# Routed experts of a mixture layer: the transposes move from TensorE to VectorE, and rows are gathered four tiles ahead

## The edit

The rows and `g` are transposed by VectorE in blocks of 32 x 32, straight into `xT` and `hT`, which get two buffers each: 16 instructions for `g` (each 32 partitions x 6 x 32 elements) and 16 for the rows (each 32 x 2 x 32). `pX`, `pT`, the identity and the copies out of them are gone. `g` is laid out in six columns of 128, of which 114 are used. The weighing moves from VectorE to ScalarE. Rows are gathered four tiles ahead instead of three. TensorE's order for one tile is now `pH` of n, `pV` of n, `pD` of n - 1; the loops are unrolled by two.

```diff
--- before.py
+++ after.py
@@ -33,7 +33,7 @@
 NE, TOPK = 8, 4
 NTE = NT
 NTILES = TOPK * NT + NE - 1
-NLIST = NTILES + 2
+NLIST = NTILES + 3
 class Signal:
@@ -1898,7 +1898,12 @@
-    HH = HF // 2
+    HH = NHT * HT // 2
+    QR = P // 32
     with ExitStack() as ctx:
         sb, ps = sbufs(nc, ctx), psums(nc, ctx)
@@ -1909,22 +1914,19 @@
             return signals[-1]
         slots = sb("slots", [P, NE * NTE + 1, 2])
-        ident5 = sb("ident5", [P, P])
         gidx = sb("gidx", [P, 1], I32)
         sidx = sb("sidx", [P, 1], I32)
         wcol = sb("wcol", [P, 1])
         zero5, step5, step6 = sb("zero5", [P, 1]), sb("step5", [P, 1]), sb("step6", [P, 1])
         xs = sb("xs", [P, D])
-        xT = sb("xT5", [P, KC, P])
+        xT = sb("xT5", [P, 2, KC, P])
         sl = sb("sl5", [P, 2, HH])
-        g = sb("g5", [P, NHT * HT])
-        hT = sb("hT5", [HT, NHT, P])
+        g = sb("g5", [P, NHT, P])
+        hT = sb("hT5", [P, 2, NHT, P])
         y = sb("y5", [P, D])
         pH = ps("pH5", [P, 2, 512])
         pV = ps("pV5", [P, 2, 512])
-        pT = ps("pT5", [P, 2, 512])
-        pX = ps("pX5", [P, 512])
         pD = ps("pD5", [P, 512])
         g_in, s_in, w_col = sig("g_in"), sig("s_in"), sig("w_col")
@@ -1932,7 +1934,7 @@
         adding = Signal(nc, sems, "p5_adding", 16, first=0)
         added = sig("added")
         moved, carried, xt_p, xt, silu, hidden, up_h, down = [signal.onward(rises) for signal, rises in before]
-        up_v, ht_p, ht_a, ht_v, scaled = sig("up_v"), sig("ht_p"), sig("ht_a"), sig("ht_v"), sig("scaled")
+        up_v, turned, scaled = sig("up_v"), sig("turned"), sig("scaled")
         done = sig("done")
         block = ctx.enter_context(nc.Block())
@@ -1950,16 +1952,12 @@
         def _(pool):
             start(pool, signals)
             pool.memset(zero5[:], 0.0).then_inc(consts.sem, 1)
-            pool.memset(ident5[:], 0.0).then_inc(consts.sem, 1)
             pool.memset(g[:], 0.0).then_inc(consts.sem, 1)
-            pool.wait_ge(consts.sem, consts.count(3))
-            pool.affine_select(out=ident5[:], in_=ident5[:], compare_op=ALU.not_equal, fill=1.0, base=0,
-                               pattern=[[-1, P]], channel_multiplier=1).then_inc(consts.sem, 1)
-            pool.wait_ge(consts.sem, consts.count(4))
+            pool.wait_ge(consts.sem, consts.count(2))
             def gather(n):
                 wait(pool, n, g_in, 1)
-                wait(pool, n, xt_p, 0)
+                wait(pool, n, xt, 0)
                 wait(pool, n, moved, 0)
                 pool.tensor_tensor(out=step5[:], in0=zero5[:], in1=zero5[:], op=ALU.add).then_inc(moved.sem, 1)
                 pool.indirect_dma_start(out=xs[:], out_offset=None, in_=xn_d, in_offset=bass.IndirectOffsetOnAxis(ap=gidx[:], axis=0)).then_inc(gathered.sem, 16)
@@ -1978,76 +1976,57 @@
             gather(0)
             gather(1)
             gather(2)
+            gather(3)
             with pool.Fori(0, NTILES - 1) as it:
-                gather(it + 3)
+                gather(it + 4)
                 add(it)
             add(NTILES - 1)
-            pool.wait_ge(gathered.sem, 16 * (NTILES + 2))
+            pool.wait_ge(gathered.sem, 16 * (NTILES + 3))
             pool.sem_inc(done.sem, 1)
         @block.tensor
         def _(pe):
             mm = nc.tensor.matmul
-            pe.wait_ge(consts.sem, consts.count(4))
             pe.wait_ge(w_in.sem, w_in.count(16 * 2 * B))
-            def rows_T(n):
-                pe.wait_ge(gathered.sem, n * 16 + 16)
-                wait(pe, n, xt, 0)
-                for c in range(KC):
-                    last = pe.transpose(pX[:, c * P:(c + 1) * P], xs[:, c * P:(c + 1) * P], ident5[:])
-                last.then_inc(xt_p.sem, 1)
-
-            def up(n, e, m, bank, signal):
+            def up(n, e, m, bank, b, signal):
                 for i in range(2):
                     for c in range(KC):
-                        last = mm(bank[:, i, 0:HH], xT[:, c, :], W12[:, DS(e, 1), c, m, i * HH:(i + 1) * HH].rearrange("p o n -> p (o n)"),
+                        last = mm(bank[:, i, 0:HH], xT[:, b, c, :], W12[:, DS(e, 1), c, m, i * HH:(i + 1) * HH].rearrange("p o n -> p (o n)"),
                                   start=(c == 0), stop=(c == KC - 1))
                 last.then_inc(signal.sem, 1)
-            def hidden_T(n):
-                wait(pe, n, hidden, 1)
-                wait(pe, n, ht_a, 0)
-                wait(pe, n, ht_v, 0)
-                for t in range(NHT):
-                    last = pe.transpose(pT[0:HT, t // 4, t % 4 * P:(t % 4 + 1) * P], g[:, t * HT:(t + 1) * HT], ident5[:])
-                last.then_inc(ht_p.sem, 1)
-
-            def down_of(n, e):
-                wait(pe, n, ht_a, 1)
-                wait(pe, n, ht_v, 1)
+            def down_of(n, e, b):
+                wait(pe, n, turned, 1)
                 wait(pe, n, scaled, 0)
                 for t in range(NHT):
-                    last = mm(pD[:, 0:D], hT[:, t, :], W3[:, DS(e, 1), t, :].rearrange("p o n -> p (o n)"), start=(t == 0), stop=(t == NHT - 1))
+                    last = mm(pD[:, 0:D], hT[0:HT, b, t, :], W3[:, DS(e, 1), t, :].rearrange("p o n -> p (o n)"), start=(t == 0), stop=(t == NHT - 1))
                 last.then_inc(down.sem, 1)
             def expert_of(n):
                 return pe.value_load(expert[0:1, DS(n, 1)], min_val=0, max_val=NE - 1)
-            def step(n, last):
+            def step(n, last, b):
                 e = expert_of(n)
                 wait(pe, n, xt, 1)
                 wait(pe, n, silu, 0)
-                up(n, e, 0, pH, up_h)
+                up(n, e, 0, pH, 1 - b, up_h)
+                wait(pe, n, hidden, 0)
+                up(n, e, 1, pV, 1 - b, up_v)
                 if last is not None:
-                    e_last = expert_of(last)
-                    hidden_T(last)
-                rows_T(n + 1)
-                up(n, e, 1, pV, up_v)
-                if last is not None:
-                    down_of(last, e_last)
-
-            rows_T(0)
-            step(0, None)
-            with pe.Fori(0, NTILES - 1) as it:
-                step(it + 1, it)
-            hidden_T(NTILES - 1)
-            down_of(NTILES - 1, expert_of(NTILES - 1))
+                    down_of(last, expert_of(last), b)
+            step(0, None, 1)
+            with pe.Fori(0, (NTILES - 1) // 2) as it:
+                for b in range(2):
+                    step(it * 2 + (b + 1), it * 2 + b, b)
+            down_of(NTILES - 1, expert_of(NTILES - 1), 0)
         @block.vector
         def _(dve):
             dve.wait_ge(loaded.sem, loaded.count(16 * 2))
-            dve.wait_ge(consts.sem, consts.count(4))
+            dve.wait_ge(consts.sem, consts.count(2))
             def tile_of(n):
                 return dve.value_load(tile[0:1, DS(n, 1)], min_val=0, max_val=NE * NTE)
@@ -2068,60 +2047,73 @@
             def hidden_of(n):
                 wait(dve, n, up_v, 1)
                 wait(dve, n, silu, 1)
-                wait(dve, n, ht_p, 0)
-                dve.tensor_tensor(g[:, 0:HF].rearrange("p (i n) -> p i n", i=2), sl[:], pV[:, :, 0:HH], ALU.mult).then_inc(hidden.sem, 1)
-
-            def features(n):
-                wait(dve, n, ht_p, 1)
-                wait(dve, n, down, 0)
-                dve.tensor_copy(hT[:, 4:NHT, :], pT[0:HT, 1, 0:(NHT - 4) * P].rearrange("p (t n) -> p t n", n=P)).then_inc(ht_v.sem, 1)
-
-            def weighed(n):
-                wait(dve, n, down, 1)
-                wait(dve, n, w_col, 1)
-                wait(dve, n, added, 0)
-                dve.tensor_scalar(y[:], pD[:, 0:D], wcol[:, 0:1], None, ALU.mult).then_inc(scaled.sem, 1)
+                wait(dve, n, turned, 0)
+                dve.tensor_tensor(g[:, :, 0:HT].rearrange("p (i t) n -> p i t n", i=2), sl[:].rearrange("p i (t n) -> p i t n", n=HT),
+                                  pV[:, :, 0:HH].rearrange("p i (t n) -> p i t n", n=HT), ALU.mult).then_inc(hidden.sem, 1)
+            def turn_rows(n, b, free):
+                dve.wait_ge(gathered.sem, n * 16 + 16)
+                if free:
+                    wait(dve, n - 1, up_v, 0)
+                for q in range(QR):
+                    for j in range(QR):
+                        last = dve.transpose(xT[32 * j:32 * (j + 1), b, :, 32 * q:32 * (q + 1)],
+                                             xs[32 * q:32 * (q + 1), :].rearrange("p (c n) -> p c n", c=KC)[:, :, 32 * j:32 * (j + 1)])
+                last.then_inc(xt.sem, 1)
+            def turn(n, b, quarters, free):
+                wait(dve, n, hidden, 1)
+                if free:
+                    wait(dve, n - 1, down, 0)
+                for q in quarters:
+                    for j in range(QR):
+                        last = dve.transpose(hT[32 * j:32 * (j + 1), b, :, 32 * q:32 * (q + 1)], g[32 * q:32 * (q + 1), :, 32 * j:32 * (j + 1)])
+                if quarters[-1] == QR - 1:
+                    last.then_inc(turned.sem, 1)
```

(49 more changed lines are left out.)

## The program it belongs to

```python
def _swiglu(u, w1, w2, w3):
    h = jnp.einsum('...d,hd->...h', u, w1)
    v = jnp.einsum('...d,hd->...h', u, w2)
    return jnp.einsum('...h,dh->...d', jax.nn.sigmoid(h) * h * v, w3)
...
out = _swiglu(x, Ws1, Ws2, Ws3)
h1 = jnp.einsum('bsd,ehd->ebsh', x, W1)
h2 = jnp.einsum('bsd,ehd->ebsh', x, W2)
eo = jnp.einsum('ebsh,edh->ebsd', jax.nn.sigmoid(h1) * h1 * h2, W3)
out = out + jnp.einsum('ebsd,bse->bsd', eo, weights)
```

## The kernel as it stood

| | before |
|---|---|
| time, median of 3 runs | 2894.53 us (2890.65 to 2911.34) |
| profiled execution, its own time | 2911.45 us |
| its span | 2909.7 us |
| its mean granted clock of TensorE | 0.917 |
| busy over the span: TensorE matmul / VectorE / ScalarE / GpSimd | 88% / 47% / 31% / 41% |
| busy from 1900 to 2300 us, in the routed part: the same four | 400.00 / 110.88 / 80.78 / 148.26 us |

### One profiled run, no edit

How to read it: one execution, slowest core, us unless ns; L and a number is a source line. 1 busy time by engine, 2 the same in 40 slices (tenths; PEclk the granted TensorE clock), 3 DMA queues, 4 the chain that set the end, 5 groups by cost and what they waited for, 6 DMA issues and landing times. The chain is left out here.

```text
span 2909.7 us, 83473 instructions
## 1 busy us (share of the span) xinstructions
PE 2549.0 (88%) x28894; PEld 2016.6 (69%) x28895; DVE 1372.2 (47%) x3807; ACT 887.7 (31%) x2092; POOL 1181.2 (41%) x1210
## 2 busy tenths in 40 slices
PE   5887764988888888889699997999999999999996
PEld 3555544777767777767578885777777777777774
DVE  3676566766666657665445553222222222222221
ACT  2555431434334334443322331222222222222221
POOL 4455442534444445344234443333333333333332
PEclk8999875988888889897799998999999999999998
DMA  2334337545354545454533331122111111111113
GB/s 49 115 120 130 90 95 136 108 97 117 83 107 101 109 94 113 93 122 83 125 110 96 111 116 53 33 32 32 32 32 32 32 32 32 32 32 32 32 32 81
DMA packets 435403, 225.95 MB, mean 78 GB/s; under 512 B 284955, under 2 KB 417520, under 8 KB 433090
## 3 DMA queue, kind: packets, MB, share of 16 engines
q1 hardware_dynamic: 399618, 180.35, 24.9%
q0 software_dynamic: 35584, 42.43, 9.4%
HBM read 138.94 MB, written 87.95 MB: 78 GB/s over the span
## 5 line engine op out<-in xcount | busy, mean ns | idle before, releaser
L2021 PE MATMUL pD<-W,hT 114*128 x1620 | 374.3, 381 | 6.4 <-DVE hT L2077 6.4
L2021 PEld LDWEIGHTS pD<-W,hT 114*128 114x128 f32 x1620 | 309.5, 191 | 68.1 <-issue 6.7
L2004 PE MATMUL pH<-W,xT 128*128 x1080 | 333.6, 451 | 1.3 <-ACT xT L2104 1.3
L2004 PE MATMUL pV<-W,xT 128*128 x1080 | 332.1, 450 | 0.0
L1446 ACT ACTIVATE Ps<-pS,nm 128x224 f32<-128x224 f32 (+7 forms) x512 | 166.6, 377 | 411.6 <-DVE nm L1291 411.6
L2109 ACT ACTIVATE sl<-pH 128x682 f32<-128x682 f32 x135 | 99.8, 739 | 616.5 <-PE pH L2004 616.5
L2004 PEld LDWEIGHTS pH<-W,xT 128*128 128x128 f32 x1080 | 205.5, 190 | 88.5 <-issue 3.3
L1169 PE MATMUL pS<-KS,Qh 64*64 64x32 f32 (+7 forms) x2048 | 216.7, 322 | 42.4 <-issue 42.0
L2004 PEld LDWEIGHTS pV<-W,xT 128*128 128x128 f32 x1080 | 194.7, 190 | 78.3
L1973 POOL DMA_INDIRECT sum_scratch<-y,sidx x135 | 214.9, 1592 | 70.7 <-issue 70.7
L2077 DVE COPY hT<-pT 114x256 f32<-114x256 f32 x135 | 57.3, 425 | 342.6 <-PE pT L2013 342.6
(11 more groups left out here) (274 smaller groups left out, 5217.5 us busy)
## 6 DMA issues: line engine op xcount, KB each, us to landing
heads_scratch<-FT SPq DMA_DIRECT2D x16, 1536.0 KB, 5.1
Fs<-heads_scratch SPq DMA_DIRECT2D x36, 512.0 KB, 5.4
W<-in_w SPq DMA_DIRECT2D x16, 684.0 KB
Fw<-heads_scratch SPq DMA_DIRECT2D x19, 512.0 KB
xt_scratch<-NPs SPq DMA_DIRECT2D x72, 128.0 KB
lane_M<-xt_scratch SPq DMA_DIRECT2D x18, 512.0 KB, 5.4
Qb<-heads_scratch SPq DMA_DIRECT2D x72, 128.0 KB, 4.9
Wb<-heads_scratch SPq DMA_DIRECT2D x72, 128.0 KB, 4.5
```

Source lines behind the costliest of these rows:

```text
L2004: last = mm(bank[:, i, 0:HH], xT[:, c, :], W12[:, DS(e, 1), c, m, i * HH:(i + 1) * HH].rearrange("p o n -> p (o n)"), start=(c == 0), stop ...
L2021: last = mm(pD[:, 0:D], hT[:, t, :], W3[:, DS(e, 1), t, :].rearrange("p o n -> p (o n)"), start=(t == 0), stop=(t == NHT - 1))
```

## A guess before measuring

VectorE was to be the limit: transposes 6.9, product wait 0.87, copies 0.45 and register reads 0.9 us sum to 9.1 us per tile; 1.05 us more on 135 tiles gives 3036 us, put at 3030 us, range 2930 to 3110 us.

## Timing with the edit

Run time went up by 18.5%.

The changed kernel takes 3445.85 us (median of 4 runs, 3433.35 to 3449.12) against 2899.06 us for the kernel before in the same comparison: a ratio of 1.185, 95% interval 1.1793 to 1.1908. It is 547 us slower. The profiled execution has a span of 3441.6 us.

What follows compares the result with a forecast made beforehand.

Steps and rivals of the forecast that it cites:

- The direction and the engine: Routed tiles: VectorE becomes the limit at 9.1 us against 8.06 us before; slower by over 1% given 0.81.
- TensorE's relief of 0.88 us per tile: Eight transposes per tile leave TensorE, saving 0.88 us, so TensorE alone would need 7.18 us per tile.
- a kernel held by TensorE: Opposite case: VectorE needs about 7.1 us, TensorE stays the limit at 7.18 us, 2775 us; faster by over 1%: 0.12.
- The price of one transpose: VectorE's 32 transposes per tile: 0.28 us for 192 elements, 0.15 us for 64, 6.9 us in all.
- The prediction's upper bound of 8.1 us: All 32 transposes on a line from a one-element copy: 0.31 us for 192 elements and 0.20 us for 64.
- the 9.1 us of the prediction: VectorE's sum per tile: transposes, wait for the whole product, three one-element copies and two register reads.
- the product with the gap behind it: On VectorE, the transposes of g must wait for the whole product, 0.87 us per tile.
- the three copies with the register reads: On VectorE per tile: 0.45 us for three one-element copies plus 0.9 us for two register reads.
- A quarter of the partitions does not shorten a transpose: VectorE's transposes on 32 partitions each were assumed to take no less time for using a quarter of the partitions.
- The register reads: Two one-element copies on VectorE need a tile number read into a register: about 0.45 us each, 0.9 us.

Runs made afterwards that it cites:

- a kernel of 2942 us: Changed kernel with the rows transposed by TensorE again and tile n + 3's row numbers written before product g of n + 1: 2942.13 us, ratio 1.0125.
- one of 3439 us: Changed kernel with the rows transposed by TensorE again, row numbers written behind half of g's transposes: 3438.66 us, ratio 1.1822.

## Looking back

### Why the prediction was wrong

**The main cause.** VectorE became the limit, at 12.05 us per tile against TensorE's 8.05 us before. It spends 10.1 us of it on 32 transposes, 0.38 us each for 192 elements and 0.25 us each for 64, because every one of them waits until the one before has ended. They wait because each writes another group of 32 partitions than its neighbour. With the same number of the same-sized transposes writing the group that they read, so that four neighbours in a row use the same groups, the kernel took 3053 us and 9.11 us per tile; with the same instructions in an order that changes the group each time it was back at 3436 us and 11.99 us. A fixed move to the next group cost nothing (9.11 us per tile again). None of these three puts the blocks where the reference needs them, so they show the price and are no way around it. So the change of group between neighbours is the cause of 2.94 us of the 4.0 us that a tile got longer, and not the move itself. The other 1.06 us are the work itself, which is longer than TensorE's 8.05 us even so. Whether a change of the group read alone makes a transpose wait, no run shows.

This is a rule that the Trainium skill states (VectorE: DVE Perf Modes, Two Vector instructions with no wait between them): an instruction is held until all earlier ones have finished if it starts in another quadrant than the last read or write of that memory. The three runs agree with it, and they give the price here: 2.94 us for 24 transposes, 0.12 us for each one that is held.

**The direction and the engine: right.** The prediction said that VectorE, and not TensorE, would set the pace, and that the kernel would get slower. It did: VectorE waits for no other engine from tile to tile and TensorE waits for it, 4.60 us in the tile read. But the loss was 547 us where 136 us were forecast, and the holding of each transpose behind the one before had no place in the prediction.

**TensorE's relief of 0.88 us per tile: right.** It was read off as the stretch from the first transpose to the next matmul. With the transposes done by eight instructions on 128 partitions, which leaves VectorE idle time, the kernel ran at 7.17 us per tile and took 2771.8 us, where the prediction had 7.18 us and 2775 us for a kernel held by TensorE. The gain is real, and in the changed kernel it is hidden behind VectorE. That kernel leaves out the moves between groups, so its time is not one that a complete kernel reached here.

**The price of one transpose: this is the step that failed.** The prediction took 0.28 us for 192 elements and 0.15 us for 64, between two bounds drawn from a 256-element transpose that holds the engine 0.36 us and a one-element copy of 0.14 us. Measured: 0.38 and 0.25 us. On 32 transposes that is 10.1 us and not 6.9 us, 3.2 us per tile, or 430 us in all. The prediction's upper bound of 8.1 us for all 32 was no bound, since the transpose and the copy that it was read from have neighbours that, like them, work on all 128 partitions and so start in the same group. Where the groups stay the same for four transposes in a row, the prices come out nearly right: the 32 took 7.2 us (2.37 and 2.31 us for those of `g`, 2.54 us for those of the rows), where 6.9 us were put. That this kernel's tile took 9.11 us, as the 9.1 us of the prediction, is partly luck: the transposes were 0.3 us dearer, the product with the gap behind it took 0.99 us and not 0.87, and the three copies with the register reads 0.82 us and not 1.35.

The Trainium skill's figures for neighbours that overlap (Vector Engine (DVE) Microarchitecture Reference, Measured stream behaviour on trn2) are 1.04 ns per element and about 75 ns per instruction; an estimate from them is 0.27 and 0.14 us. The full-width transposes here agree, 0.28 and 0.13 us apart: (2309.83 - 2309.27) / 2 us and, for the short ones, (0.58 - 0.20) / 3 us, with 0.20 us for the last one.

**A quarter of the partitions does not shorten a transpose: right.** The prediction assumed it without a row. On 128 partitions the record of a 192-element transpose is 334 to 380 ns long with a median of 338, on 32 partitions it is 327 ns where it overlaps and 369 ns where it is held. So 16 instructions do what four would do at full width.

**The register reads: too dear.** They were put at 0.9 us on top of 0.45 us for the three copies. From the first copy to the next transpose it is 0.84 us in all (2905.54 to 2906.38), with only 0.35 us of idle time for a read. With eight full-width transposes, which end sooner, the idle time at the same place was 0.77 and 0.70 us, so the long row of transposes seems to cover part of the read. This took 0.5 us off the error: 3.2 us too little for the transposes, 0.5 us too much here and 0.1 us too little for the gap behind the product leave 2.8 us, of the 2.95 us by which the tile was missed.

### What to carry to other kernels

Before moving a 128 x 128 transpose to VectorE, count its instructions and not its elements: the 16 block moves of the matrix each join another pair of groups, so no order of them alone lets neighbours share both. Price each at its full duration and not at the distance that wide neighbours keep in a profile, and look for a way to put instructions with equal groups next to each other. When the price of a short instruction is taken from a longer one, check whether its neighbours in the trace change the partitions that they start on, as the new ones would. Here the rows and `g` need the same 16 pairs of groups, so a transpose of each with the same pair could stand side by side; no run tried it.

When a load is moved in the order of one engine, look at which engine will wait for it: asking for the gathered rows behind a product and eight transposes, about 4 us later, turned a kernel of 2942 us into one of 3439 us.

### What the runs showed of the hardware that was not expected

Two things. First, a transpose that is not held is also shorter by itself, not only earlier: 327 ns against 369 ns for 192 elements and 194 ns against 236 ns for 64. That is why an overlap was worth 0.12 us and not the 0.09 us worked out from the start times alone. The lines of the kernel whose transposes write the group that they read, shortest, median and longest in ns (the longest are those where the group changes):

```profile
L2061 DVE STREAM_TRANSPOSE xT<-xs x96: 190/194/242, 2300.6 to 2348.4; 32x64 f32<-32x64 f32 x96
L2072 DVE STREAM_TRANSPOSE hT<-g x85: 323/327/374, 2299.8 to 2349.9; 32x192 f32<-32x192 f32 x85
```

Second, TensorE's granted clock in the routed part fell from 1.00 to 0.87 with the change, a mean between its levels of 2.4 and 1.2 GHz. The matmuls of `pD`, which come right behind an idle time of up to 4.6 us in the tile read, took 517 ns on average where they took 381 ns before. In the kernel with 9.11 us per tile TensorE also sat idle ahead of `pD`, but for 230.2 us in all and not 434.5, and there the clock was 1.00. The windows of 1900 to 2300 us, first after the change, then with each transpose writing the group that it reads, and the line of `pD` before the change:

```profile
1900.00:2300.00 400.00, 292.76 (x927) 204.61 (x925) 365.06 (x1196) 36.84 (x66) 98.75 (x132) 0.87 0.13 22
1900.00:2300.00 400.00, 327.03 (x1230) 229.28 (x1229) 368.33 (x1581) 49.13 (x88) 131.37 (x176) 1.00 0.17 29
```

```profile
L2021 PE MATMUL pD<-W,hT 114*128 x1620 | 374.3, 381 | 6.4 <-DVE hT L2077 6.4
```

The slower clock seems to have cost little here, since VectorE waited for nothing of TensorE's. But it makes TensorE look nearer to its limit than it is: the matmuls of `pD` are busy for 562.0 us after the change and 374.3 us before, for the same work.
